# A two-layer graph network on one core: bfloat16 streams under zero weights behind each batch of the second layer's scatter matmuls

**Profile.** The page is one execution under the profiler, slowest core; times in us unless marked ns, Lnnn a source line. Parts: engine busy times, 40 slices in busy tenths (PEclk is TensorE's granted clock), DMA queues, the critical chain, the costliest instruction groups (busy, mean ns, idle before and its releaser), DMA issues. The chain is left out here.

```text
span 2173.8 us, 32985 instructions
## 1 busy us (share of the span) xinstructions
PE 1370.2 (63%) x7045; PEld 1081.4 (50%) x7047; DVE 1550.4 (71%) x4551; ACT 1066.2 (49%) x2756; POOL 1568.7 (72%) x1593
## 2 busy tenths in 40 slices
PE   1331624526163442616288888888659999999998
PEld 0220523315152331405144555455449999999998
DVE  5447667586776858676759999999666766776776
ACT  1341635435163543626258888888614544443331
POOL 5777777777777777777777777777737777777740
PEclk9775866758586775858578888888775555555555
DMA  6531423224132322312157787777558888887740
GB/s 95 93 98 26 121 66 101 83 58 127 26 113 73 108 78 67 90 36 59 34 159 230 235 250 238 231 238 234 179 133 188 195 188 189 192 189 176 155 109 20
DMA packets 445804, 287.00 MB, mean 132 GB/s; under 512 B 363297, under 2 KB 394383, under 8 KB 445681
## 3 DMA queue, kind: packets, MB, share of 16 engines
q1 hardware_dynamic: 388455, 237.18, 39.5%
q0 software_dynamic: 50496, 48.42, 9.8%
q10 hardware_dynamic: 6730, 0.21, 0.8%
HBM read 172.85 MB, written 116.72 MB: 133 GB/s over the span
## 5 line engine op out<-in xcount | busy, mean ns | idle before, releaser
L590 POOL DMA_INDIRECT work<-in_x,idx_stage x784 | 770.0, 982 | 249.8 <-issue 235.2
L1362 PE MATMUL ps<-rec,work 128*128 x2368 | 520.8, 422 | 31.4 <-issue 19.9
L1362 PEld LDWEIGHTS ps<-rec,work 128*128 128x128 f32 x2368 | 510.3, 332 | 42.1 <-issue 41.2
L431 POOL DMA_INDIRECT agg<-rec,row_i x392 | 416.0, 1061 | 122.2 <-issue 118.5
L1289 POOL DMA_INDIRECT rec<-vt,edge_tab x392 | 370.6, 946 | 120.9 <-issue 115.7
L743 PE MATMUL ps<-ident,work 128*128 128x128 f32 x392 | 81.3, 370 | 424.5 <-ACT work L631 424.2
L631 ACT ACTIVATE work<-work,small 128x64 f32<-128x64 f32 x784 | 265.8, 426 | 115.8 <-DVE small L859 115.8
L743 PEld LDWEIGHTS ps<-ident,work 128*128 128x128 f32 x392 | 62.4, 190 | 436.1 <-ACT work L631 436.1
L1312 ACT ACTIVATE ps<-ps,rec 128x64 f32<-128x64 f32 x784 | 168.9, 303 | 124.0 <-PE ps L1362 122.2
L1393 DVE TENSOR_TENSOR work<-ps,norm_x 128x1024 f32<-128x1024 f32 x152 | 185.6, 1221 | 37.2 <-PE ps L1362 28.6
L1404 DVE TENSOR_TENSOR work<-ps,work x152 | 105.1, 691 | 124.0 <-ACT ps L1312 107.4
(11 more groups left out here) (221 smaller groups left out, 2147.3 us busy)
## 6 DMA issues: line engine op xcount, KB each, us to landing
work<-in_x SPq DMA_DIRECT2D x98, 512.0 KB, 4.0
agg<-work SPq DMA_DIRECT2D x49, 520.0 KB
work<-agg SPq DMA_DIRECT2D x49, 520.0 KB, 4.3
x1t<-work SPq DMA_DIRECT2D x49, 512.0 KB, 5.2
vt<-work SPq DMA_DIRECT2D x49, 512.0 KB
work<-vt SPq DMA_DIRECT2D x98, 256.0 KB
work<-x1t SPq DMA_DIRECT2D x98, 256.0 KB
out_x<-work SPq DMA_DIRECT2D x97, 256.0 KB, 2.9
```

The lines of the kernel that those rows point to most:

```text
L431: pool.indirect_dma_start(agg, bass.IndirectOffsetOnAxis(ap=row_i[:, a:a + 1].bitcast(U32), axis=0), rec[:, a, 0:ROW], None, bounds_check= ...
L590: pool.indirect_dma_start(xg[s][:, a:a + D], None, x, bass.IndirectOffsetOnAxis(ap=idx_stage[s][:, i:i + 1].bitcast(U32), axis=0), bounds_ ...
L1362: last = pe.matmul(acc[:, bass.ds(to[k], D)], onehot[:, r * OH + k * P:r * OH + (k + 1) * P], msgs[:, bass.ds(of[k], D)], start=False, sto ...
```

**Starting point.**

| what | value |
|---|---|
| time, median of 3 runs | 2179.66 us (2172.57 to 2179.66) |
| the profiled execution's own time | 2175.59 us |
| its span | 2173.8 us |
| PE busy in the span | 1370.2 us (63%) |
| DVE busy in the span | 1550.4 us (71%) |
| VectorE's one-hots, L1393 | 152 times, mean 1221 ns |
| VectorE's additions to a bank, L1404 and L1406 | 152 times each, mean 691 and 687 ns |
| ScalarE's scaling, L1312, eight to a bank | 784 times, mean 303 ns |
| first gather of the second layer issued (timeline) | 1605.73 us |
| first scatter matmul (timeline) | 1621.71 us |

**Reference program.**

```python
def reference(x, src, dst, edge_attr_16, ...):
    edge_index = stack([src, dst])
    h = maximum(layernorm(x), 0)
    x = x + L0_gnn(h, edge_index, edge_attr_16, ...)
    h = maximum(layernorm(x), 0)
    x = x + L1_gnn(h, edge_index, W, b)
    return x

def L1_gnn(x, edge_index, W, b):
    loops = arange(N)
    row = concatenate([edge_index[0], loops]); col = concatenate([edge_index[1], loops])
    deg = segment_sum(ones, col); dis = where(deg > 0, rsqrt(deg), 0)
    h = x @ W
    msgs = h[row] * (dis[row] * dis[col])[:, None]
    return segment_sum(msgs, col) + b        # (100000, 64) float32
```

**Modification.** Each batch of the second layer now ends with four matmuls whose weights are zeros (`nothing`) and whose moving operand is 256 float32 columns of the batch's own one-hots, read as 512 bfloat16 columns; they add zero to the bank that the batch's last matmul wrote. The registers of the next batch are loaded between the eight matmuls and these four, and only the first batch of each loop turn loads them ahead of its waits. The signal `batches_done` moves to the last of the four. At the start of the layer TensorE does 24 bfloat16 matmuls of 256 columns before its first wait.

```diff
+STREAMS = 4
             @block.tensor
             def _(pe):
+                for a in range(24):
+                    pe.matmul(bank_of(acc, 2 + a % 5)[:, 0:2 * P], ident[:, 0:D].bitcast(BF16), ident[:, :].bitcast(BF16),
+                              start=True, stop=True)
                 pe.wait_ge(step_floats, 1)
...
+                    def load_columns(r):
+                        _, columns = nc.values_load_multi_w_load_instructions(
+                            step_tab[0:1, bass.ds(i * STEP_TAB + r * 2 * BATCH, 2 * BATCH)],
+                            engines=[mybir.EngineType.PE], min_val=0, max_val=(ET - 1) * D,
+                            skip_runtime_bounds_check_because=clamped)
+                        to = [nc.s_assert_within(c, 0, (TILES_BANK * ACC - 1) * D,
+                                                 skip_runtime_bounds_check_because=clamped) for c in columns[:BATCH]]
+                        return to, columns[BATCH:]
+                    to, of = load_columns(0)
                     for r in range(OH_RING):
-                        at = i * STEP_TAB + r * 2 * BATCH
-                        _, columns = nc.values_load_multi_w_load_instructions(
-                            step_tab[0:1, bass.ds(at, 2 * BATCH)], engines=[mybir.EngineType.PE],
-                            min_val=0, max_val=(ET - 1) * D, skip_runtime_bounds_check_because=clamped)
-                        of = columns[BATCH:]
-                        to = [nc.s_assert_within(c, 0, (TILES_BANK * ACC - 1) * D, skip_runtime_bounds_check_because=clamped)
-                              for c in columns[:BATCH]]
                         wait_alone(pe, seeded, needs[r] & 127)
                         wait_alone(pe, groups_in, needs[OH_RING + r] & 127)
                         wait_alone(pe, hot_made, i * OH_RING + (r + 1))
                         for k in range(BATCH):
-                            last = pe.matmul(acc[:, bass.ds(to[k], D)],
-                                             onehot[:, r * OH + k * P:r * OH + (k + 1) * P],
-                                             msgs[:, bass.ds(of[k], D)],
+                            pe.matmul(acc[:, bass.ds(to[k], D)],
+                                      onehot[:, r * OH + k * P:r * OH + (k + 1) * P],
+                                      msgs[:, bass.ds(of[k], D)],
+                                      start=False, stop=True, skip_group_check=True)
+                        bank = (to[BATCH - 1] // 512) * 512
+                        if r + 1 < OH_RING:
+                            to, of = load_columns(r + 1)
+                        for c in range(STREAMS):
+                            at = r * OH + c % 4 * 256
+                            last = pe.matmul(acc[:, bass.ds(bank, 512)], nothing[:, 0:P], onehot[:, at:at + 256].bitcast(BF16),
                                              start=False, stop=True, skip_group_check=True)
                         last.then_inc(batches_done, 1)
```

**Estimate beforehand.** TensorE bounded the second layer; with a faster clock the gathers would: last issued at 2097, plus 3 landing, 6 for two batches, 6 to 8 finishing, gives 2113 us. With a few back for half clock: 2120 us, range 2102 to 2170.

**Outcome.** Slower: a run takes 2.7% more time than it did.

| | before | after |
|---|---|---|
| time, median of 4 runs | 2177.64 us (2172.57 to 2179.66) | 2235.39 us (2226.05 to 2244.52) |
| ratio after to before | | 1.0269, 95% interval 1.0221 to 1.0316 |
| profiled execution, its span | 2175.59 us, 2173.8 | 2244.52 us, 2242.7 |

The change made the kernel 2.7% slower. Nearly all of it lies between the first and the last batch of the second layer: from the start of the first batch to the start of the last it took 541.7 us before and takes 609.2 us after, 67.5 us more where the spans differ by 68.9.

What follows compares the result with a forecast made beforehand.

Steps and rivals of the forecast that it cites:

- A batch at full clock takes 2.7 us, about 3.2 us at 0.86: Second layer, TensorE: 1.73 us for a batch's records plus 1.0 for four streams at full clock, against 3.69 us before.
- The register loads hide behind the streams: TensorE in the second layer: register loads, put at 0.43 us a batch, would be covered by the four streams.
- The clock rises with the streams: Second layer: four added streams a batch would lift TensorE's granted clock from 0.50 to something like 0.86.
- the 0.86 of the dense stage: Granted clock in the dense stage, where wide matmuls fill TensorE, busy only 82.43%; something like it was expected with streams.
- The strongest way to slower: Second layer: clock stays 0.50, a batch takes 3.47 + 1.9 = 5.4 us, 148 batches add about 250; slower overall had 0.14.
- The gathers set the end, at 2097 us: End of the second layer: gathers go at 1.25 us each whatever TensorE does, the last issued at about 2097 us.
- VectorE's turn of 2.86 us: VectorE in the second layer: 1.22 + 0.69 + 0.69 us and gaps of about 0.26, below what the gathers allow.
- the 6.4 us from the last matmuls to the end: Kernel's end: all was over 6.4 us after the last scatter matmuls before; forecast 6 to 8 for scaling, adding, storing.

**Why the prediction was wrong.**

The forecast was 2120 us and 81% for faster; the kernel took 2235.39 us against 2177.64, ratio 1.0269. The main cause is that TensorE's own queue sets the pace once the clock is full. The program gives it a load of 16 registers for every batch (1.10 us at the shortest, 1.11 at the median, up to 2.28) beside waits and issue, and a batch at full clock takes 3.89 us, more than the 3.69 us it took at half clock before. So the higher clock gains nothing, while every batch that falls in a stretch of half clock pays 1.7 us of array time for its streams and takes 4.99 us. Of the 67.5 us lost, 46 lie in those batches at half clock and 22 in all others. With only 8 registers loaded a batch (the messages of the first batch multiplied throughout, everything else unchanged) the changed kernel took 2147.96 us, 87 less. The same cut without streams gave 2154.72 us: with the shorter load the streams cost nothing, with the full load they cost 58 us.

The queue was the limit even before the change. Its loads (1.50 us a batch on the mean) and the rest of its work (2.03 us inside a loop turn, 2.60 across its head) add up to 3.68 us a batch, all that a batch took, while the array at half clock needs 3.43: with half the register load 292 of its records ran in one unbroken row of 62.56 us. A faster array had next to nothing to gain there, and the streams' own instructions raised the queue's sum to 3.86 us. The other engines' work explains little: VectorE's one-hots took 1.22 us each and ScalarE's scaling 0.303 us before and after, and over the layer TensorE stood idle for VectorE for 14 us, where it had been 3.

- **A batch at full clock takes 2.7 us, about 3.2 us at 0.86.** This is the step that failed. The array's part was right: the streams start about 1.82 us after the batch's first matmul (1.73 forecast) and the next batch 0.87 us after them (1.0 forecast), and with half the register load some batches did start 2.68 to 2.78 us apart. The queue's part was left out. I had read 0.43 us, the array's idle time at a batch's edge before, as the length of the register load. It was only what stuck out of it: the load takes 1.10 us or more, and while it ran the array at half clock was still busy with matmuls issued earlier. The row to read was the register load's own, in the kernel before: 1100/1158/2157 ns.
- **The register loads hide behind the streams.** They did not: they stand ahead of the streams in one queue, and the first stream started only behind them (a load that ended at 1945.4 us, the stream at 1945.66). But the order isn't the cause: with the streams put ahead of the load the kernel took 2217.53 us, and a batch at full clock 3.91 us. With the order of the loads changed and no streams at all, nor the 24 matmuls in front, it took 2175.96 us, ratio 1.0006.
- **The clock rises with the streams.** Right in kind: 0.80 on the mean over 1700 to 2100 us. But the 0.86 of the dense stage, which the forecast went by, was a mean too, and I used it as one speed. The clock goes between 0.50 and 1.00: after the change 35 whole batches ran at half clock and took 4.99 us, 46 of the 67.5 us lost. With two streams a batch the clock stayed at 0.50 and the kernel took 2245.91 us; with eight it was at 0.93 over the same 400 us and the kernel took 2242.18.
- **The strongest way to slower: 5.4 us a batch at half clock, 2430 us.** The price was near (4.99 us, or 3.31 from the first matmul to the first stream and 1.71 for the streams), but it applied to a quarter of the batches alone. The slower outcome that came, full clock with a queue too slow to use it, was not among those I named.
- **The gathers set the end, at 2097 us.** The last is issued at 2096.86 us, as forecast, but the batches end 139 us later, so that bound was never reached. With half the register load TensorE comes nearer to it: its last scatter matmul comes at 2137 us.
- **VectorE's turn of 2.86 us, the 6.4 us from the last matmuls to the end.** Both held: 2.82 us where VectorE waits for nobody, and 6.4 us. The 24 matmuls in front took 4.45 us, in idle time for the most part. The first scatter matmul starts at 1622.96 us, 1.25 later than before, but in four other kernels with the same 24 matmuls it starts at 1619.96 to 1622.58, so no cost of theirs can be seen.

What stays open: why 37% of the loads took over 1.4 us (they do so before the change as well); what makes the clock change level in one batch and not in another; and how much of the gain with half the load is the shorter load and how much the greater share of full clock that came with it.

**What to carry to other kernels.**

Before buying a faster array, sum the time of the engine's queue for one round of the loop (waits, issue, register loads), from the queue's own rows: while the array is slow, that work is hidden and its idle time shows nearly nothing of it. Here the queue needed 3.68 us a batch on the mean and that was the measured pace, so the room was about nil whatever the clock did, though the array looked busy for 93% of the time. Filler work has to be priced at both clocks, because a clock that goes up and down makes the kernel pay the full price in the slow stretches.

**What the runs showed of the hardware.**

- In the second layer the clock did not rise although TensorE was busy for 93.42 of 100 us before the change, with unbroken rows of 64 records. With two bfloat16 streams of 512 columns a batch (98.69 of 100 us busy) it stayed at 0.50, with four it alternated (mean 0.80 over 1700 to 2100 us), with eight it was 0.93 over the same stretch.
- A register load in TensorE's queue took 0.59 us for 8 registers and 1.10 us for 16 at the shortest, at either clock of the array; 23 to 37% of those with 16, by the kernel, took 1.4 to 2.3 us.
- With 8 registers loaded a batch and not 16, the mean clock with the same four streams was 0.88 and not 0.80 over 1700 to 2100 us.
